# Order of the gate products and the precision split of two shared down products in a fused recurrent, expert and low-rank kernel

### What does this kernel compute?

```python
# L0: gated recurrence over the steps of a sequence
f, i = sigmoid(x @ Wf.T + bf), sigmoid(x @ Wi.T + bi)
fn, inn = f / (f + i + EPS), i / (f + i + EPS)
log_c = cumsum(log(fn + EPS))
x = x + cumsum(exp(log_c[-1] - log_c_shifted) * inn * (x @ Wh.T + bh)) + exp(log_c) * h0
# L1: two shared experts (hidden 256) and top 2 of eight routed experts (hidden 128)
shared = sum(((silu(x @ w1[e].T) * (x @ w3[e].T)) @ w2[e].T) for e in range(2)) / 2
routed = sum((gelu(x @ r1[e].T) @ r2[e].T) * gates[:, e:e+1] for e in range(8))
x = x + (shared + routed) / 4
# L2: linear layer with a low-rank term for each sequence; L3: masked gain
x = x + gelu(x @ W.T + bias + low_rank(x) + b)
x = x + mask * x
```

### What does the change do?

TensorE does the gate products of g+2 ahead of all four shared downs instead of between the second and the third (from group 1 on). From group 2 on (`SD_FROM`) the first two shared downs (`SD`) are done in three float32r passes; ScalarE writes their high parts between its silus, VectorE their low parts, both into the gate tiles of the previous group; the weights are split once, in group 1. VectorE takes the third shared tile before `normalize(g + 1)`, and the fourth before `suffix_product(g + 1)`.

```diff
--- before.py
+++ after.py
@@ -21,6 +21,8 @@
 MIDDLE = (2, 3, 4, 5, 6)
 NM = len(MIDDLE)
 APART = 3
+SD = 2
+SD_FROM = 2
 
 WF, WI, WH = 0, 1, 2
 W1, W3, WR = 0, SU, 2 * SU
@@ -121,6 +123,16 @@
         h_gated = [sb(f"h_gated{p}", [128, N]) for p in range(NH)]
         gated_hi = [sb(f"gated_hi{p}", [128, N], F32R) for p in range(NM)]
         gated_lo = [sb(f"gated_lo{p}", [128, N], F32R) for p in range(NM)]
+        old_gates = [t[:].bitcast(F32R) for t in gates]
+
+        def shared_hi(g, s):
+            return old_gates[1 - g % 2][:, 2 * s * N:(2 * s + 1) * N]
+
+        def shared_lo(g, s):
+            return old_gates[1 - g % 2][:, (2 * s + 1) * N:(2 * s + 2) * N]
+
+        shared_w_hi = sb("shared_w_hi", [128, SD, 128], F32R)
+        shared_w_lo = sb("shared_w_lo", [128, SD, 128], F32R)
         x2 = sb("x2", [128, N])
 
         v_in = [sb(f"v_in{p}", [GB * R, 128]) for p in range(2)]
@@ -181,6 +193,7 @@
         expert_mm, gelu_ready, h_gated_ready, down_mm = sem("expert_mm"), sem("gelu_ready"), sem("h_gated_ready"), sem("down_mm")
         first_lo_ready = sem("first_lo_ready")
         down_split, gated_hi_ready, gated_lo_ready = sem("down_split"), sem("gated_hi_ready"), sem("gated_lo_ready")
+        shared_w_split, shared_hi_ready, shared_lo_ready = sem("shared_w_split"), sem("shared_hi_ready"), sem("shared_lo_ready")
         x2_ready = sem("x2_ready")
         lowrank_mm, w_eff_ready, linear_mm = sem("lowrank_mm"), sem("w_eff_ready"), sem("linear_mm")
         act2_ready, x3_ready, out_ready = sem("act2_ready"), sem("x3_ready"), sem("out_ready")
@@ -345,11 +358,19 @@
                     nc.scalar.activation(silu[s % 2][:], PAIRS[s][0][:], ACT.Silu).then_inc(silu_ready, 1)
                     if s == 1 and g >= 2:
                         output(g - 2)
+                    if s in (1, 2) and g >= SD_FROM:
+                        shared_high(g, s - 1)
                     if s == 1 and g == 0:
                         split_x1(0)
                     if s == 2 and g == 0:
                         act.wait_ge(r1_loaded, 16)
                         nc.scalar.activation(w_hi[:, WR:UPS, :], w_raw[:, WR:UPS, :], ACT.Copy).then_inc(routed_split, 1)
+
+            def shared_high(g, s):
+                act.wait_ge(h_shared_ready, SU * g + s + 1)
+                if s == 0:
+                    act.wait_ge(h_gated_ready, E * g)
+                nc.scalar.activation(shared_hi(g, s), h_shared[:, s, :], ACT.Copy).then_inc(shared_hi_ready, 1)
 
             def gelu(g, e):
                 act.wait_ge(expert_mm, E * g + e + 1)
@@ -441,6 +462,8 @@
                         nc.scalar.activation(w_gate_hi[:], w_gate[:], ACT.Copy).then_inc(gate_weight_split, 1)
                     if e == 2 and g >= 1 and nxt:
                         split_x1(g + 1)
+                    if e == 3 and g == SD_FROM - 1:
+                        nc.scalar.activation(shared_w_hi[:], w_down[:, 0:SD], ACT.Copy).then_inc(shared_w_split, 1)
                     if e == 4 and g == 0:
                         act.wait_ge(s1_loaded, 16)
                         act.wait_ge(s3_loaded, 16)
@@ -703,6 +726,14 @@
                 if g >= 2:
                     dve.wait_ge(down_mm, k - E + 1)
                 tt(gated_lo[i][:], h_gated[k % NH][:], gated_hi[i][:].bitcast(F32), ALU.subtract).then_inc(gated_lo_ready, 1)
+
+            def shared_down_low(g, s):
+                dve.wait_ge(shared_hi_ready, SD * (g - SD_FROM) + s + 1)
+                tt(shared_lo(g, s), h_shared[:, s, :], shared_hi(g, s).bitcast(F32), ALU.subtract).then_inc(shared_lo_ready, 1)
+
+            def shared_down_weights_low():
+                dve.wait_ge(shared_w_split, 1)
+                tt(shared_w_lo[:], w_down[:, 0:SD], shared_w_hi[:].bitcast(F32), ALU.subtract).then_inc(shared_w_split, 1)
 
             def residual2(g):
                 dve.wait_ge(down_mm, E * (g + 1))
@@ -853,12 +884,15 @@
                 gates_out(g)
                 if g + 2 == APART:
                     x_low(APART)
+                shared(g, 2)
                 if nxt:
                     normalize(g + 1)
-                shared(g, 2)
+                if g >= SD_FROM:
+                    shared_down_low(g, 0)
+                    shared_down_low(g, 1)
+                shared(g, 3)
                 if nxt:
                     suffix_product(g + 1)
-                shared(g, 3)
 
             def experts(g):
                 nxt = g + 1 < GROUPS
@@ -886,6 +920,8 @@
                 gated_low(g, 4)
                 if g == 1:
                     mask_gain()
+                if g == SD_FROM - 1:
+                    shared_down_weights_low()
 
             first_step()
             for g in range(1, GROUPS):
@@ -1024,6 +1060,16 @@
                     pe.wait_ge(inp_cand_ready, 2)
                 if g >= 1 and s == 0:
                     pe.wait_ge(x2_ready, g)
+                if g >= SD_FROM and s < SD:
+                    n = SD * (g - SD_FROM) + s + 1
+                    if g == SD_FROM:
+                        pe.wait_ge(shared_w_split, 2)
+                    pe.wait_ge(shared_hi_ready, n)
+                    nc.tensor.matmul(ACC[:], shared_w_hi[:, s, :], shared_hi(g, s), start=(s == 0), stop=False)
+                    nc.tensor.matmul(ACC[:], shared_w_lo[:, s, :], shared_hi(g, s), start=False, stop=False)
+                    pe.wait_ge(shared_lo_ready, n)
+                    nc.tensor.matmul(ACC[:], shared_w_hi[:, s, :], shared_lo(g, s), start=False, stop=False)
+                    return
                 pe.wait_ge(h_shared_ready, SU * g + s + 1)
                 nc.tensor.matmul(ACC[:], w_down[:, s, :], h_shared[:, s, :], start=(s == 0), stop=False)
 
@@ -1094,10 +1140,12 @@
                     linear(g - 1)
                     shared_up(g, 2)
                     shared_up(g, 3)
+                if g >= 1 and g + 2 < GROUPS:
+                    gates_pre(g + 2)
                 shared_down(g, 0)
                 shared_down(g, 1)
-                if g + 2 < GROUPS:
-                    gates_pre(g + 2)
+                if g == 0:
+                    gates_pre(2)
                 shared_down(g, 2)
                 shared_down(g, 3)
                 for e in range(5):
```

### What does the profiler show before the change?

The page is one execution under the profiler, slowest core; times in us unless marked ns, Lnnn a source line. Parts: engine busy times, 40 slices in busy tenths (PEclk is TensorE's granted clock), DMA queues, the critical chain, the costliest instruction groups (busy, mean ns, idle before and its releaser), DMA issues.

```text
span 221.0 us, 3044 instructions
## 1 busy us (share of the span) xinstructions
PE 213.1 (96%) x900; PEld 145.3 (66%) x900; DVE 183.2 (83%) x383; ACT 176.0 (80%) x299; POOL 54.3 (25%) x48
## 2 busy tenths in 40 slices
PE   8899999999989899999999999999999999999993
PEld 8676465485756667676766767677767855675762
DVE  3796979998899968988889878989789796993684
ACT  2896998948879688996899788996799747954872
POOL 0002063322450225321260225321260225100100
PEclk9999999999999999999999999999999999999999
DMA  6990064005500256002910256003810157004801
GB/s 193 320 331 9 13 254 156 0 1 191 202 0 0 72 155 246 0 0 89 320 64 0 54 170 248 3 0 89 317 63 3 54 119 299 0 3 124 317 25 70
DMA packets 10128, 25.27 MB, mean 114 GB/s; under 512 B 1408, under 2 KB 3456, under 8 KB 9984
## 3 DMA queue, kind: packets, MB, share of 16 engines
q1 hardware_dynamic: 9680, 24.81, 32.9%
q10 hardware_dynamic: 432, 0.27, 0.4%
HBM read 22.45 MB, written 2.62 MB: 113 GB/s over the span
## 4 chain that ended last, share of the span: by engine, by line
PE 37%; ACT 23%; DVE 15%; issue 9%; DMA 9%; POOL 3%; SPq 2%; DVEq 0%; POOLq 0%; ACTq 0%
ACT L276 7%; ACT gated_hi L369 6%; DMA gates<-gate_dram 5%; PE bank L1028 5%; PE bank L1074 5%; DMA gate_dram<-gate_T 4%; PE bank L925 4%; ACT bank L356 3%; PE bank L919 3%; PE bank L921 3%; PE bank L920 3%; PE bank L973 3%; POOL x_decay L486 3%; DVE scaled_cum L597 2%; DVE h_gated L689 2%
## 5 line engine op out<-in xcount | busy, mean ns | idle before, releaser
L919 PE MATMUL bank<-x_hi,w_hi 128*128 128x512 f32 x105 | 54.8, 522 | 0.0
L276 ACT ACT_TABLE_LOAD x39 | 50.0, 1283 | 1.4 <-PEq L1207 0.7
L689 DVE TENSOR_TENSOR h_gated<-bank,gates 128x512 f32<-128x512 f32 x56 | 37.3, 682 | 6.8 <-DMA gates<-gate_dram 4.2
L920 PE MATMUL bank<-x_hi,w_lo 128*128 128x512 f32 x105 | 41.1, 392 | 0.0
L921 PE MATMUL bank<-x_lo,w_hi 128*128 128x512 f32 x105 | 41.1, 391 | 0.0
L356 ACT ACTIVATE bank<-bank 128x512 f32<-128x512 f32 x56 | 32.4, 581 | 9.5 <-PE bank L921 8.7
L1028 PE MATMUL bank<-h_shared,w_down 128*128 128x512 f32 x64 | 30.0, 593 | 0.2 <-DVE h_shared L679 0.2
L1074 PE MATMUL bank<-h_gated,w_down 128*128 128x512 f32 x58 | 29.5, 595 | 0.4 <-DVE h_gated L689 0.4
L919 PEld LDWEIGHTS bank<-x_hi,w_hi 128*128 128x128 f32 x105 | 19.7, 188 | 12.8 <-issue 9.3
L920 PEld LDWEIGHTS bank<-x_hi,w_lo 128*128 128x128 f32 x105 | 19.8, 188 | 10.4 <-issue 7.7
L679 DVE SCALAR_TENSOR_TENSOR h_shared<-silu,bank 128x512 f32<-128x512 f32 x32 | 21.8, 680 | 4.2 <-ACT silu L345 3.9
(11 more groups left out here) (151 smaller groups left out, 385.1 us busy)
## 6 DMA issues: line engine op xcount, KB each, us to landing
gates<-gate_dram SPq DMA_DIRECT2D x32, 512.0 KB, 5.7
out_T<-out_sb SPq DMA_DIRECT2D x7, 256.0 KB, 2.0
x_all<-in_xT SPq DMA_DIRECT2D x1, 1280.0 KB, 9.8
u_in<-in_uD SPq DMA_DIRECT2D x8, 128.0 KB, 3.1
x_all<-in_xT SPq DMA_DIRECT2D x3, 256.0 KB, 4.1
w_raw<-in_r1T SPq DMA_DIRECT2D x1, 512.0 KB, 6.3
w_down<-in_r2T SPq DMA_DIRECT2D x1, 512.0 KB, 7.9
gate_dram<-gate_T SPq DMA_DIRECT2D x8, 64.0 KB
```

What stands on the lines that cost most here:

```text
L276: nc.scalar.preload_act_table_set(name)
L689: tt(h_gated[k % NH][:], UP[e][:], gates[g % 2][:, e * N:(e + 1) * N], ALU.mult).then_inc(h_gated_ready, 1)
L919: nc.tensor.matmul(out, w_hi[:, w, :], hi, start=True, stop=False)
L920: nc.tensor.matmul(out, w_lo[:, w, :], hi, start=False, stop=False)
```

### How long did it take before?

| | |
|---|---|
| median of 3 runs | 222.27 us |
| the profiled execution | 222.84 us, its span 221.0 us |
| PE busy | 213.1 us (96%), 900 matmuls |
| VectorE (DVE) busy | 183.2 us (83%) |
| ScalarE (ACT) busy | 176.0 us (80%) |
| GpSimd (POOL) busy | 54.3 us (25%) |
| busy between 95 and 119 us | PE 24.00, DVE 20.77, ACT 21.08, POOL 7.47 of 24.00 us |
| one group in the middle | 24.99 us (the logarithm of the gate sum, line 308, starts at 94.96 and 119.95 us) |
| granted clock | 0.999 |

### What was expected?

Middle groups were taken as bound by a ring over VectorE, GpSimd and ScalarE of about 24.99 us, beside a full TensorE. Gains of 1.1 us less some 0.4 us give 222.27 - 0.7 = 221.6 us, between 220.3 and 222.8.

### Faster or slower?

Run time went up by 2.3%.

| | before | after |
|---|---|---|
| median (4 runs each) | 222.4 us | 227.73 us (227.13 to 228.03) |
| ratio to before | | 1.0234, 95% interval 1.0206 to 1.0262 |
| the profiled execution, its span | 222.84, 221.0 us | 227.13, 225.3 us |
| PE busy | 213.1 us (96%), 900 matmuls | 213.3 us (95%), 912 matmuls |
| VectorE busy | 183.2 us (83%) | 193.9 us (86%) |

The change made the kernel 2.3% slower, by 5.3 us, where a gain of 0.7 us was forecast (221.6 against 222.27 us); 227.73 us lies outside the range. The granted clock of TensorE was 0.999 in both profiled executions, so the clock is not the cause.

The account below looks back on a forecast made before the run.

Parts of the forecast that it names:

- TensorE saves 0.33 us a group: TensorE, six groups: two shared downs in three passes, 0.69 instead of 0.855 us each, take off 2.0 us in all.
- ScalarE's two high parts fit its idle time ahead of the silus: ScalarE: two high parts, about 0.6 us each, fit the 0.59 and 0.76 us idle before the third and fourth silu.
- VectorE's two low parts fit the 1.35 us that it idled ahead of the candidates: VectorE: low parts of 1.2 to 1.28 us a group fill the 1.35 us idle for the last gate product.
- From the candidates the chain over the scans and GpSimd's addition to the tile x1 that ScalarE splits takes its old time, so a group takes 24.99 us as before or 0.1 us less: Serial ring, candidates to next group's first silu: about 24.99 us with added work; groups 2 to 5 gain about 0.1 us each.
- Groups 6 and 7 gain the full 0.33 us each, as they have no gate products and fewer scans: Last two groups: without gate products and with fewer scans, each gains the whole 0.33 us that TensorE saves.
- The one-time split of the weights and the earlier gate products of group 1 cost 0.4 us: Weight split, and group 1's gate products reaching TensorE before their low part: together take some 0.4 us back.
- The strongest way to the slower side was that the low parts delay the suffix scan and so the chain, 223.6 us: VectorE: low parts delay suffix scan beyond idle time, 0.3 us in each of five groups, 223.6 us; chance of slower 0.10.

### Why the forecast of a small gain failed

The forecast was 221.6 us, a gain of 0.7 us; the kernel took 227.73 us instead of 222.4 us.

The main cause: the change moved a GpSimd product beside a small copy and a scan on VectorE's serial chain, and they were held until it ended. The copy took 0.73 instead of 0.16 us and each group in the middle (the period) 25.52 instead of 24.99 us. The steps of the forecast one by one:

**TensorE saves 0.33 us a group.** Right for the products themselves: the two shared downs take 1.37 us in passes where they took 1.71 us.

**ScalarE's two high parts fit its idle time ahead of the silus.** Right: the fourth silu still waited 0.26 us for TensorE.

**VectorE's two low parts fit the 1.35 us that it idled ahead of the candidates.** Right: from the first shared tile to the candidates it took 7.46 us before and after. That used up the idle time, so from here on anything added to VectorE lengthened the group.

**From the candidates the chain over the scans and GpSimd's addition to the tile x1 that ScalarE splits takes its old time, so a group takes 24.99 us as before or 0.1 us less.** This step failed, and it holds the main cause. I carried the durations behind the candidates over from the old trace, without asking what GpSimd does at that moment. The change put the suffix scan behind the fourth shared tile, right ahead of the candidates. GpSimd's product, which starts when that scan ends and takes 1.19 us, used to be over before the candidates, mostly in VectorE's idle time; now it ran beside the copy of the carry and the decay scan. The copy took 0.73 instead of 0.16 us in the middle groups and ended 0.02 us after the product; in group 6, where the copy had been held before the change already (0.79 us), the scan now took 2.26 instead of 1.23 us. The period rose from 24.99 to 25.52 us, and TensorE waited about 0.55 us for VectorE's second residual ahead of the linear layer.

That GpSimd's running instruction holds VectorE is shown from three sides. With the suffix scan moved ahead of the fourth shared tile, all work kept, the kernel took 223.94 us (1.0050 of before), the copy 0.16 us, the period 24.97 us. With VectorE's program that of the change and GpSimd's product over half of its columns, the other half left out (0.69 us), it took 224.23 us (1.0061), the copy 0.23 us, the period 25.04 us. With two GpSimd products that nobody waits for added to the kernel before, it took 228.63 instead of 222.81 us, and the copy 1.28 us. The rival, that 1.2 us more vector work a group is simply too much, had the first two at 227.7 us and the third unchanged; it falls. Putting the scan back ahead of the fourth tile took the ratio from 1.0234 (1.0189 on another chip) to 1.0050, so by the medians 1.8 of 2.3% go with it, or 1.4 of 1.9%. The profiles place less: 2.2 us between the new information of group 2 and that of group 6 (101.57 and 99.34 us) and 0.3 us behind it, some 1.1%. The rest of that difference is not placed; these two kernels were not timed on the same chip. The Trainium skill, "SBUF — State Buffer", section "Who interferes with whom", says that VectorE and GpSimd share a pair of SBUF ports, that a copy in a two-port mode or an instruction with two SBUF inputs is fully blocked by a GpSimd instruction that started first and reads SBUF, and that an instruction with at most one SBUF input outside those modes is not. The traces agree: the candidates and the shared tiles, which read one operand from a PSUM bank, took 0.66 to 0.75 us beside GpSimd's product, as without it, while the copy and the decay scan ended late. That it is the ports, and not something else that the two engines share, no run here shows.

**Groups 6 and 7 gain the full 0.33 us each, as they have no gate products and fewer scans.** This failed too. Without the gate products nothing stands between the shared up products and the downs, and TensorE reached the low passes before VectorE had made the low parts: it waited 1.5 and 0.2 us for them. From the new information of group 6 to the end of VectorE's last operation it took 48.1 instead of 47.1 us, and still 47.8 us with the scan put first. With the scan put first and the split ended at group 5 the kernel took 222.06 us against 222.24 us before (0.9982, interval 0.9956 to 1.0007), against 1.0050 with the split to the end.

**The one-time split of the weights and the earlier gate products of group 1 cost 0.4 us.** Not seen: group 1 was 0.15 us shorter.

**The strongest way to the slower side was that the low parts delay the suffix scan and so the chain, 223.6 us.** It named the instruction but not the mechanism, and was 4 us short: neither VectorE nor TensorE waited for the scan's result, VectorE was held by the instruction of GpSimd that used it.

With the suffix scan ahead of the fourth tile the 0.33 us a group in the middle are still missing: the period was 24.97 us. TensorE did save 0.34 us in the gate products and downs (4.77 instead of 5.11 us), but the step into the linear layer took it 0.55 instead of 0.25 us, for VectorE's second residual. So the chain over VectorE and ScalarE with the added work in it is about as long as TensorE's old work, as was forecast. The change without the three-pass downs, its order alone, ran at a period of 24.82 us and 221.7 us (0.9959, interval 0.9923 to 0.9995): in the middle groups the split costs more than it brings.

Of the 4.3 us between the two profiled spans, 2.1 lie in the four middle periods, which is the hold, and 1.0 in groups 6 and 7, which is in the main the wait for the low parts; group 1 gives 0.15 us back. The rest is open. 0.6 us lie ahead of group 1, where the two kernels do the same; over eight profiles the first GpSimd sum started anywhere from 16.6 to 18.0 us, so I put no cause to it. Another 0.8 us lie behind VectorE's last operation. All four profiles with the split in groups 6 and 7 had 2.7 to 3.1 us there, all four without it 2.1 to 2.2 us, and only those with the split showed 10 instead of 9 packets on the instruction queue q14. Nothing was run to isolate that.

### What carries over to other kernels?

When work is moved into an engine's idle time, ask also what that idle time was hiding on the engine that shares its ports. Set each GpSimd instruction against what VectorE does at that moment. In this kernel the operations with one operand in PSUM kept their duration beside GpSimd's product; the copy and the scans, with all operands in SBUF, did not, and they are what to move out of its way. A small copy whose duration has grown, without any idle time ahead of it, is how such a wait looks in a profile.

### What did the runs show of the hardware?

- The hold shows as a longer duration of the held instruction, not as a wait: a 128x4 copy took 0.14 to 0.17 us alone and 0.73, 0.79 or 1.28 us beside GpSimd's product, ending about 0.02 us after it. Already in the kernel before it took 0.79 us in group 6.
- Which VectorE instruction is held depends on the moment: in group 4 of the kernel with two spare GpSimd products the copy slipped between two of them and took 0.16 us, and the scan behind it took 2.19 instead of 1.23 us.
- It goes both ways. GpSimd's product of the suffix, which started first, took 1.18 to 1.20 us at full width in all groups. But a spare GpSimd product that started at about the moment of the decay scan took 2.30 instead of 1.27 us, and the next scan on VectorE, behind it, 2.26 instead of 1.21 us.
